# Moved root chains, a copy between exponentials, late expert weights and a last sum on VectorE in a transformer kernel

### What does this kernel compute?

```python
x = x + L0_xattn(layernorm(x), ctx)   # 16 heads of 64, 128 more memory keys and values
x = x + L0_ffn(layernorm(x))          # again a layernorm inside, 128 -> 512 -> 128, silu, + 0.5 * z
x = x + L1_xattn(layernorm(x), ctx)   # 16 heads of 8
x = x + L1_ffn(layernorm(x))          # router of 8 experts, top 2, capacity 320; shared part + routed part

# the last layer
gate, up = silu(einsum('ech,ehi->eci', xg, rg)), einsum('ech,ehi->eci', xg, ru)
eout = einsum('eci,eih->ech', gate * up, rd)
routed = zeros_like(xf).at[dispatch].add(eout * w * valid)
shared = silu(x @ sg) * (x @ su) @ sd
return shared + routed
```

### What does the change do?

Five things. The order of fills and of the front in the first attention's last round moves to earlier steps, and the statistics of rows 0 to 11 move into the round before; those of the first round are placed differently among its steps. In every round but the last, from the second step on, ScalarE's first copy of transposed probabilities stands between the two groups of exponentials. The expert weights are loaded after the second chunk's keys. In the first chunk of the second attention the inputs of the third are transposed after the attend. The last section's rows are added to the output's rows on VectorE and stored, in place of an accumulating DMA.

```diff
--- before.py
+++ after.py
@@ -145,8 +145,7 @@
 FILLS_BEFORE = ["xt", "q0", "k0", "v0", "q1", "k1", "v1", "wo", "q2", "k2", "v2", "ka", "q3", "k3", "kb"]
 FILLS_ROUND = ["pv0", "v3", "xt", "wo", "k0", "q0", "pv1", "v0", "k1", "q1",
                "pv2", "v1", "k2", "ka", "q2", "pv3", "v2", "k3", "kb", "q3"]
-FILLS_LAST = ["pv0", "v3", "wo", "pv1", "pv2", "f0", "f1", "pv3", "pv4", "wo'"]
-FRONT_AT = 2
+FILLS_LAST = ["pv0", "v3", "f0", "wo", "pv1", "f1", "pv2", "pv3", "pv4", "wo'"]
 HALVED = ["xt", "ka", "kb"]
 FILLS_ABSENT_FIRST = 1
 
@@ -522,20 +521,21 @@
                 for mm in range(4):
                     quad = r.pair * 8 + 2 * mm
                     if not (r.last and mm == 3):
-                        for b in range(2):
-                            exps(quad + 2 + b, (2 * mm + 2 + b) % 4)
+                        exps(quad + 2, (2 * mm + 2) % 4)
+                        if mm and not r.last:
+                            copy_pT(r, mm, 0, quad)
+                        exps(quad + 3, (2 * mm + 3) % 4)
                     if mm == 0 and not r.last:
                         hi_of_fill(r, "xt")
-                    copy_pT(r, mm, 0, quad)
-                    if r.last and mm == FRONT_AT:
-                        scale_front(r, 0)
+                    if r.last and mm < 2:
+                        scale_front(r, mm)
+                    if mm == 0 or r.last:
+                        copy_pT(r, mm, 0, quad)
                     copy_pT(r, mm, 1, quad + 1)
                     if mm >= 2 and not r.last:
                         hi_of_fill(r, "ka" if mm == 2 else "kb")
                     if not r.last:
                         keep_q(r, mm)
-                    if r.last and mm == FRONT_AT:
-                        scale_front(r, 1)
                     if r.last and mm == 3:
                         act.activation(touched[:], cols[:, 0:1], ACT.Silu)
 
@@ -726,6 +726,8 @@
                         project_v(r, 3)
                         if not r.last:
                             transpose_inputs(r, r.pair + 2)
+                        else:
+                            transpose_front(r, 0)
                     elif not r.last:
                         project_v(r, mm - 1)
                     transpose_probs((2 * mm) % 4, quad)
@@ -735,8 +737,8 @@
                         project_out_and_v1(r, "wo", not r.first, not r.last)
                     elif not r.last:
                         project_q_or_k(r, f"k{mm}")
-                    elif mm == FRONT_AT:
-                        transpose_front(r, 0)
+                    elif mm == 1:
+                        transpose_front(r, 1)
                     elif mm == 3:
                         up_front(0)
                         up_front(1)
@@ -748,8 +750,6 @@
                             if mm >= 2:
                                 project_k1(r, "ka" if mm == 2 else "kb")
                         project_q_or_k(r, f"q{mm}")
-                    elif mm == FRONT_AT:
-                        transpose_front(r, 1)
                     elif mm == 3:
                         up_front(2)
                         up_front(3)
@@ -949,10 +949,10 @@
                             lo_of_fill(r, "xt")
                     elif not r.last:
                         keep_k(r, mm)
-                    if r.last and mm == FRONT_AT:
-                        norms_front(r, 1)
                     if ahead:
                         invert_total(quad + 3, 1)
+                    if r.last and mm == 0:
+                        norms_front(r, 1)
                     if mm == 0:
                         residual_and_v1(r, "wo", not r.first, not r.last, r.pair)
                     copy_pT(quad + 1, 1)
@@ -962,32 +962,32 @@
                         lo_of_fill(r, "ka" if mm == 2 else "kb", r.pair)
                     if mm == 2 and not r.first and not r.last and r is not LAST_BUT_ONE:
                         normalise(r.pair + 2)
-                    if r.last and mm >= FRONT_AT:
-                        lo_of_front(r, mm - FRONT_AT)
+                    if r.last and mm < 2:
+                        lo_of_front(r, mm)
                     if r.first:
 
                         if mm == 0:
                             dve.wait_ge(x_loaded[1], 48)
-                        if mm < 2:
-                            rest.moments(4 + 6 * mm, 10 + 6 * mm)
-                        elif mm == 2:
+                            rest.moments(4, B)
+                        elif mm == 1:
                             rest.aggregate()
                             rest.guess()
-                            rest.step()
-                        else:
-                            rest.step()
-                            rest.step()
+                        elif mm == 2:
+                            for _ in range(3):
+                                rest.step()
                             normalise(2)
-                    if r.last:
-
-                        if mm == 0:
+                    if r is LAST_BUT_ONE:
+
+                        if mm == 1:
+                            bank, n = r.fill("wo")
+                            dve.wait_ge(misc_done[bank], n + 1)
                             early.moments(0, EARLY)
-                        elif mm == 1:
+                        elif mm == 2:
                             early.aggregate()
                             early.guess()
-                            early.step()
-                            early.step()
-                            early.step()
+                        elif mm == 3:
+                            for _ in range(3):
+                                early.step()
                             norms_front(r, 0)
             rest, early = RowStatistics(dve, chain, m, 4, B), RowStatistics(dve, chain, m, 0, EARLY, both=True)
             LAST_BUT_ONE = Round(PAIRS - 2)
@@ -1329,12 +1329,10 @@
 
                     sp.wait_ge(shifted_full, c.pair * UNITS + 3)
                     place_keys(1 - c.parity, 1, c.pair * 2 + 3)
+                    if c.first:
+                        m.load_experts(sp)
 
                 m.blank_blocks(sp)
-
-                for b in range(2):
-                    sp.wait_ge(queries_in[b], 64)
-                m.load_experts(sp)
                 chunks(sp, chunk)
 
             @block.gpsimd
@@ -1531,11 +1529,13 @@
                             next_scores(3)
                         if half == 1 and ahead:
                             transpose_maxima(c.pair * 2 + (b + 1))
-                        if w == 3 and c.loads_ahead:
+                        if w == 3 and c.loads_ahead and not c.first:
                             transpose_inputs(c.fill("xt"), c.pair + 2)
                         if not (c.first and w == 0):
                             attend(c, 2 * w - 1)
                             attend(c, 2 * w)
+                        if w == 3 and c.first:
+                            transpose_inputs(c.fill("xt"), c.pair + 2)
                         if w == 0 and not c.last:
                             project_q(c.fill("qb"), 1)
                         if w == 2 and not c.first:
@@ -1942,6 +1942,7 @@
         gu_full, s_ready, a_ready, down_full = sem("m_gu_full"), sem("m_s_ready"), sem("m_a_ready"), sem("m_down_full")
         weights_ready, added, stored = sem("m_weights_ready"), sem("m_added"), sem("m_stored")
         shared_read, expert_read, late_ready, late_added = sem("m_shared_read"), sem("m_expert_read"), sem("m_late_ready"), sem("m_late_added")
+        late_loaded = sem("m_late_loaded")
         late_part = sb("m_late", [P, 4, D])
         chained = sem("m_chained")
 
@@ -2014,6 +2015,12 @@
                     expert_round(i)
                 sp.wait_ge(stored, 64)
                 sp.wait_ge(added, 16 * len(SLOT_TILES) * E)
+
+                sp.dma_start(late_part[:], out[LATE:B].rearrange("b s d -> s b d")).then_inc(late_loaded, 16)
+                for b in range(2):
+                    sp.wait_ge(late_ready, b + 1)
+                    t = LATE + 2 * b
+                    sp.dma_start(out[t:t + 2].rearrange("b s d -> s b d"), late_part[:, 2 * b:2 * b + 2, :]).then_inc(late_added, 16)
                 sp.wait_ge(late_added, 32)
 
             @block.gpsimd
@@ -2046,12 +2053,6 @@
                         pool.indirect_dma_start(out_rows, bass.IndirectOffsetOnAxis(ap=token[0:rows, e, c:c + 1], axis=0),
                                                 eo[0:rows, e % 4, c, :], None, bounds_check=B * P - 1, oob_is_err=False,
                                                 compute_op=ALU.add).then_inc(added, 16)
-
-                pool.wait_ge(added, 16 * len(SLOT_TILES) * E)
-                for b in range(2):
-                    pool.wait_ge(late_ready, b + 1)
-                    t = LATE + 2 * b
-                    pool.dma_start(out[t:t + 2].rearrange("b s d -> s b d"), late_part[:, 2 * b:2 * b + 2, :], accum_op=ALU.add).then_inc(late_added, 16)
 
             @block.tensor
```

(4 more changed lines are left out.)

### What did one profiled run look like?

One profiled execution on the slowest core, in us unless ns is written; L12 is line 12 of the kernel. 1 busy time (PEld: TensorE's weight loads), 2 busy tenths in 40 slices (PEclk: granted clock), 3 DMA queues, 4 the chain that ended last, 5 costly groups with the idle time before them and its releaser, 6 DMA issues. The chain is left out here.

```text
span 698.3 us, 15586 instructions
## 1 busy us (share of the span) xinstructions
PE 634.3 (91%) x5603; PEld 546.9 (78%) x5603; DVE 450.2 (64%) x1111; ACT 358.2 (51%) x1003; POOL 279.6 (40%) x276
## 2 busy tenths in 40 slices
PE   6879699999999999999889978999989999899995
PEld 5768597888989888888668845666658888888885
DVE  5568857577676757677766877777876633345431
ACT  3356444667475646667356734556552232355430
POOL 3066447433342434424320317533520277025562
PEclk9889989999999999999899989999997999999998
DMA  8210500000000000000004462333302011335321
GB/s 296 82 69 1 93 9 2 8 0 0 7 0 8 0 8 0 0 0 0 1 1 135 123 185 77 100 91 93 93 16 76 12 51 32 94 91 118 48 19 15
DMA packets 50585, 35.91 MB, mean 51 GB/s; under 512 B 4837, under 2 KB 45849, under 8 KB 50540
## 3 DMA queue, kind: packets, MB, share of 16 engines
q1 hardware_dynamic: 42812, 26.57, 13.9%
q0 software_dynamic: 7152, 7.51, 5.5%
q10 hardware_dynamic: 576, 1.25, 0.5%
HBM read 16.56 MB, written 6.38 MB: 33 GB/s over the span
## 5 line engine op out<-in xcount | busy, mean ns | idle before, releaser
L395 POOL TENSOR_TENSOR probs<-probs,rec 128x1024 f32<-128x1024 f32 x64 | 120.4, 1893 | 203.3 <-DVE rec L878 202.7
L481 ACT ACTIVATE probs<-psS,nmx 128x256 f32<-128x256 f32 x256 | 117.1, 483 | 68.4 <-DVE nmx L868 68.4
L868 DVE TENSOR_REDUCE nmx<-psS 128x4 f32<-128x1024 f32 x64 | 75.4, 1218 | 13.8 <-PE psS L636 13.7
L2366 DVE TENSOR_TENSOR m_a<-m_s,m_psU 128x256 f32<-128x256 f32 (+1 forms) x96 | 42.4, 443 | 62.0 <-ACT m_s L2194 61.8
L647 PE MATMUL psT<-ident,probs 128*128 128x128 f32 x512 | 72.9, 284 | 8.1 <-ACT probs L491 4.4
L2194 ACT ACTIVATE m_s<-m_psG 128x256 f32<-128x256 f32 (+1 forms) x96 | 38.4, 402 | 76.3 <-PE m_psU L2061 76.2
L636 PE MATMUL psS<-k,q 64*128 64x256 f32 x512 | 68.1, 408 | 2.8 <-ACT probs L481 2.8
L647 PEld LDWEIGHTS psT<-ident,probs 128*128 128x128 f32 x512 | 57.9, 145 | 15.6 <-ACT probs L491 7.2
L491 ACT COPY probs<-psT 128x512 f32<-128x512 f32 x64 | 38.7, 605 | 52.6 <-PE psT L647 52.6
L636 PEld LDWEIGHTS psS<-k,q 64*128 64x128 f32 x512 | 49.3, 197 | 13.0 <-issue 3.9
L2046 POOL DMA_INDIRECT out<-m_eo,m_token x24 | 36.7, 1529 | 52.3 <-ACT m_eo L2210 31.3
(11 more groups left out here) (302 smaller groups left out, 1634.6 us busy)
## 6 DMA issues: line engine op xcount, KB each, us to landing
s_kc<-k1T SPq DMA_DIRECT2D x16, 256.0 KB
s_k_blocks<-k1T SPq DMA_DIRECT2D x64, 48.0 KB
s_q_blocks<-wq POOLq DMA_DIRECT2D x64, 48.0 KB, 2.1
s_k_blocks<-zeros SPq DMA_DIRECT2D x1, 2048.0 KB, 10.0
sgu_raw<-in_L_ffn_rg SPq DMA_DIRECT2D x8, 256.0 KB, 3.3
sgu_raw<-in_L_ffn_ru SPq DMA_DIRECT2D x8, 256.0 KB, 3.9
rd<-in_L_ffn_rd SPq DMA_DIRECT2D x8, 256.0 KB, 4.3
gathered<-zeros SPq DMA_DIRECT2D x1, 1572.0 KB, 11.7
```

The costliest lines, as they stand in the source:

```text
L395: pool.tensor_tensor(part, part, rec[:, unit % 2, :].rearrange("p (h k) -> p h k", k=1).to_broadcast([P, 4, 256]), ALU.mult).then_inc(prob ...
L481: last = act.activation(pr[:, slot, r, i, :], psS[:, unit, r, 256 * i:256 * i + 256], ACT.Exp, bias=nmx[:, unit, h:h + 1], accum_out=total ...
L868: dve.tensor_reduce(nmx[:, unit, :], psS[:, unit, :, :].rearrange("p r (i k) -> p (r i) k", i=2), AX_X, ALU.max, negate=True).then_inc(max ...
L2366: dve.tensor_tensor(dst, s[:, k % 2, 0:n], psU[:, k % 2, 0:n], ALU.mult).then_inc(a_ready, 1)
```

### What were the times without the change?

| | |
|---|---|
| median of 3 runs | 701.37 us (698.64 to 702.79) |
| profiled execution | 700.09 us, its span 698.3 us |
| busy: PE, DVE, ACT, POOL | 634.3, 450.2, 358.2, 279.6 us |
| chain that ended last | PE 17%, DVE 4%, ACT 2% of the span |
| POOL's scaling of the probabilities (L395) | 120.4 us busy, 203.3 us idle before |
| exponentials (L481) and their sums on ACT | 117.1 and 55.2 us busy |
| row maxima on DVE (L868) | 75.4 us busy |
| expert weights from DRAM, 256 KB each, on SyncE's queue | 3.3 to 4.3 us from issue to landing |

### Did it help?

The edit saved 1.5% of the run time.

The changed kernel took 688.88 us (median of 4 runs, 688.73 to 690.29) against 701.54 us before (698.64 to 702.79): 12.7 us faster. The estimated ratio is 0.985 with a 95% interval of 0.982 to 0.989; the quotient of the two medians is 0.982. The profiled executions are 698.3 and 686.9 us long, 11.4 us apart.

What follows compares the result with a forecast made beforehand. TensorE was taken to pace the first attention's steady rounds, single waits its last round, the second attention's first chunk and the tail; 701.4 - 3 - 0.5 - 2 - 2 gave about 694 us, predicted 694.0, between 688.5 and 699.5.

Steps and rivals of the forecast that it cites:

- The sum that gave 694: Whole kernel: 701.4 - 3 (statistics) - 0.5 (copy) - 2 (keys) - 2 (end), about 694 us.
- one term of the wrong sign: First attention's last two rounds: moving the statistics chain one round earlier was to gain 3 us net.
- Statistics out of the last round: First attention's last round: removing the statistics chain gives back about 5 us, less 2 us charged, 3 us net.
- The 5 us that leave the last round: First attention's last round: bn_stats ahead of row maxima, TensorE's wait, roots and normalised rows; removal gives about 5 us.
- the same 2 us: Charge for the chain landing in the round before, holding up the next maxima, and for the front's earlier scaling on ScalarE.
- The copy between the exponentials: First attention's rounds: ScalarE's earlier copy frees TensorE's transposes sooner; half a microsecond gained for all rounds.
- the rival that this starves it: Copy starves ScalarE by some 0.4 us in 21 steps; with late weights holding GpSimd, about 705 us; slower 0.07.
- Keys ahead of the expert weights: Second attention's first chunk: TensorE's waits for key blocks and a normalised pair shrink, part returning on VectorE; 2 us gained.
- Late weights: Slower case: late expert weights hold GpSimd's splitting ahead of the second chunk's queries; with ScalarE starved, about 705 us; slower 0.07.
- The end: Kernel's tail: VectorE's add costs what the copy did, and a plain SyncE store replaces the accumulating DMA; about 2 us saved.
- the term for the issuer: Kernel's tail: a store from SyncE needs no software issue by GpSimd; part of the about 2 us saved.
- the accumulation, named beside it: Kernel's tail: a plain store needs no read of the output; part of the same about 2 us saved.

### Why was the prediction right, and where it was wrong?

The forecast of 694.0 us, faster, had the direction and held the time in its range of 688.5 to 699.5 us, 0.4 us from its lower end; the kernel took 688.9 us against 701.5 us. The main cause of the measured 12.7 us is not one thing. Four parts gain: the end, above all GpSimd no longer issuing the last store (4.3 us), the copy's place (about 3.2 us), the first round's statistics (1.9 to 4.6 us) and the order of the keys and the expert weights (about 2 us). Against them stands one part that costs, the move of the last round's statistics and of the feed-forward's inputs (3.4 us). Together that is 8 to 11 us; the spans of the two traces differ by 11.4 us, of which 1.1 us lie in a stretch that the change does not touch. The sum that gave 694 had one term of the wrong sign and three that were too small or absent. That the time fell into the range is in part luck: the term of the wrong sign, 6.4 us off, and the others, off by about as much and more the other way, made up for each other.

- **Statistics out of the last round: forecast 3 us gained, measured 3.4 us lost.** The step that failed: that the round before has slack on VectorE and takes the chain for 2 us. With this part alone put back the kernel took 684.5 us against 688.9 us (up to 2.3 us of it can be the difference of two sittings), and the last two rounds 83.0 in place of 86.4 us. The 5 us that leave the last round are there against the kernel before (the time from its second step's scores to the last residual fell from 35.8 to 30.8 us), but only 3.7 us of them against the kernel with this part alone put back (34.6 us). In that round TensorE had 5.9 us of idle time that the chain partly fills. In the round before it is busy for 38.6 of 38.7 us, so each delay of the row maxima stops it: two steps grew by 1.3 and 1.1 us, the first step of the last round by 4.75 us, with a wait of 2.50 us and a granted clock of 0.88 where it had been 1.00. The feed-forward's inputs moved with the statistics, and their scaling on ScalarE, charged in the same 2 us, holds TensorE up too: it stands ahead of a copy that TensorE waits 2.03 us for, against 0.80 us with this part put back. How the 3.4 us divide between the two no run shows.
- **The copy between the exponentials: forecast 0.5 us, measured about 3.2 us.** The mechanism was right: TensorE's transposes waited for it. The size was not; the wait of 0.63 us recurs in the fourth step of every steady round, and the three steps give back 0.52, 0.06 and 0.06 us. With the copy put back rounds 2 to 5 (of eight, counted from 0) took 157.8 us in place of 155.3 us, and round 6 took 0.7 us more. ScalarE does stand still for the transposes, up to 1.34 us in a step, but the rival that this starves it did not come: the step has room for it.
- **The first round's statistics: not in the sum at all.** They were named in the description of the change and given no price. With the old placement the next round's first step took 19.0 us in place of 13.2 us: 4.6 us of Newton steps and normalised rows in front of the row maxima, 3.2 us of them two instructions that take 0.17 us each when GpSimd does not hold them up, and a TensorE wait of 4.28 us. The first round's own steps give back part. The kernel took 691.9 us against 688.9 us.
- **Keys ahead of the expert weights: forecast 2 us, measured 1.8 to 2.7 us.** Right in kind and size: the wait on the key blocks (2.36 us) went, and the one on the normalised pair shrank from 2.88 to 0.39 us in the changed kernel's trace, to about 1.85 us in the five others that load the weights late; of these 3.4 to 4.9 us some came back as waits on VectorE. With the weights alone put back ahead of the keys the stretch from the second attention's first row maxima to the inputs of its fourth chunk took 39.9 us in place of 38.1 us. Late weights did not hold up GpSimd: its splitting began at 414.5 us, straight behind the queries' copies.
- **The end: forecast 2 us, measured 4.3 us.** Right in kind; the term for the issuer was too small, and the accumulation, named beside it, has only 0.4 us of it. With VectorE's sum kept and plain stores issued by GpSimd the distance from VectorE's last instruction to the end was 6.52 us, with the accumulating DMA 6.96 us, with SyncE 2.66 us. What holds up the end with GpSimd as the issuer is not the store's landing: GpSimd's closing DRAIN instruction ends 4.8 us behind its last issue, and 3.3 us after the plain store has landed. The Trainium skill, page "DMA: Bandwidth & Descriptors", section "Specifications", puts the first byte at about 1 us from GpSimd and about 0.6 us from SyncE. The traces agree with that direction: 2.3 us from issue to landing for GpSimd's plain 128 KB store, 1.8 us for SyncE's. But this difference, 0.5 us, is none of the 3.9 us, as the landing does not end the span there.

### What carries over to other kernels?

Work moved off a round pays only if the round that takes it has slack on the engine that the work holds up, not on the one that does it: compare TensorE's busy time with the length of both rounds first. A small wait in a loop is to be multiplied by its rounds before it is called small. Where a kernel ends with a store, try it from SyncE, even if that needs a load and an add beside it, and look at what GpSimd issued last and when its DRAIN ends. To compare two kernels that differ by 1%, cut both spans at instructions that they share.

### What did the runs show of the hardware?

- After a last DMA issued by GpSimd the span went on for 3 us (684.7 to 687.7 us) without a byte moved or an engine busy. GpSimd's closing DRAIN fills them: it ended 4.8 us after the end of GpSimd's last issue in the kernel before, in the one with the accumulating DMA and in the one with a plain store from GpSimd (693.3 to 698.1, 683.4 to 688.2 and 682.7 to 687.5 us), and 4.6 us after it in the changed kernel (674.0 to 678.6 us), where SyncE's store covers it. What GpSimd does in that time no run here shows.
- Some of VectorE's short instructions were stretched while GpSimd worked. The timeline of the changed kernel in the first round:

```profile
59.99 1.89 POOL L394 TENSOR_TENSOR probs<-probs,rec 128x1024 f32<-128x1024 f32 x1
60.68 1.24 DVE L115 TENSOR_SCALAR root_tmp<-mean_var 128x12 f32<-128x12 f32 x1
61.84 1.27 POOL L409 TENSOR_TENSOR w2f<-k1T 128x512 f32<-128x512 f32 x1
61.95 1.19 DVE L80 TENSOR_SCALAR root_tmp<-root_tmp 128x12 int32<-128x12 int32 x1
```

  The two of VectorE take 0.17 to 0.18 us elsewhere, and both end within 0.04 us of the end of GpSimd's instruction. In the kernel with the first round's statistics back over its steps two more took 1.25 and 1.92 us in the same way. The Trainium skill states on the page "SBUF — State Buffer", section "SBUF: two separate sides", that the port pair shared by the two engines goes for a whole instruction to the one that starts first and that the other blocks; for VectorE it names instructions in a two-port mode and those with two inputs in SBUF. These rows agree: GpSimd's instruction started first, by 0.69 and 0.11 us. Whether VectorE's ran in such a mode no run shows. A reciprocal at 341.17 us, inside an instruction of GpSimd that began at 339.70 us and took 1.89 us, was not held up (0.18 us). A chain of short root steps beside a busy GpSimd can be longer than the sum of its parts.
- The same code took longer where TensorE's granted clock was lower. The stretch from the inputs of the second attention's fourth chunk to VectorE's last instruction took 252.2 us in the three traces whose clock stood at 1.00 throughout it. With 6.8 us of it at the lower level (1.2 GHz in place of 2.4; worked out from the granted clock) it took 255.0 us, with 10.2 us 255.5 to 255.7 us (three traces), with 13.7 us 257.4 us. What makes the clock fall in one execution and not in the other stays open. Such a difference is as large as the parts studied here, and larger than the scatter of 1.6 us within the changed kernel's own four runs.
